# Issuing the state products of retention between the two products of the feed-forward

### What is the reference?

```python
ln_x = layer_norm(x, ln1_g[i], ln1_b[i])
q, k, v, xo = split(ln_x @ proj_w[i] + proj_b[i], 4)
scores = einsum('bhld,bhmd->bhlm', q, k) * D            # D[n, m] = gamma ** (n - m), n >= m
ret = einsum('bhlm,bhmd->bhld', scores, v)
x = x + (ret * silu(xo)) @ reto_w[i] + reto_b[i]
h = layer_norm(x, ln2_g[i], ln2_b[i])
x = x + gelu(h @ ffn1_w[i] + ffn1_b[i]) @ ffn2_w[i] + ffn2_b[i]
```

### Which lines change?

`retention(t)` is cut in two. `earlier_tokens(t)` holds the products with state and half state; for tiles 0 to 2 it is issued after the last of the first feed-forward products and before the second ones. For tile 3 it is issued just before that tile's `retention`, ahead of its wait for `masked`. The first product of a tile opens the bank (`start=True`) for tiles 0 and 3 alone, where every tile did before.

```diff
-                def retention(t):
+                def earlier_tokens(t):
+
                     if t == 0:
                         if r.past():
                             pe.wait_ge(res1, r.count(2, 0))
-
                         if r.past(PHASES):
                             pe.wait_ge(state_ok, r.count(1, 1 - PHASES))
-                        pe.wait_ge(vx_ok, r.count(1, 1))
                         pe.wait_ge(half_ok, r.count(1, 1))
                         pe.wait_ge(qd_ok, r.count(1, 1))
-                    pe.wait_ge(masked, r.count(TILES, t + 1))
-
                     dst = F[0] if t == TILES - 1 else RET
-
+                    opens = t in (0, TILES - 1)
                     for g in range(QUAD):
                         nc.tensor.matmul(dst[quad(g), t * P:(t + 1) * P], state[quad(g), ly, st, t, :],
-                                         qd[quad(g), t, :], start=True, stop=False, skip_group_check=True)
+                                         qd[quad(g), t, :], start=opens, stop=False, skip_group_check=True)
                     for g in range(QUAD):
                         nc.tensor.matmul(dst[quad(g), t * P + HALF:(t + 1) * P], half_state[quad(g), t, :],
                                          qd[quad(g), t, HALF:P], start=False, stop=False, skip_group_check=True)
+
+                def retention(t):
+                    if t == 0:
+                        pe.wait_ge(vx_ok, r.count(1, 1))
+                    pe.wait_ge(masked, r.count(TILES, t + 1))
+                    dst = F[0] if t == TILES - 1 else RET
                     for c in range(CHUNKS):
...
                 if has_f:
                     ffn1([2])
                     ffn1([3])
+                if has_r:
+                    for t in range(TILES - 1):
+                        earlier_tokens(t)
+                if has_f:
                     for t in range(TILES):
                         ffn2(t)
...
                 if has_r:
-                    retention(3)
+                    earlier_tokens(TILES - 1)
+                    retention(TILES - 1)
```

### What does the profiler show before the change?

How to read it: one execution, slowest core, us unless ns; L and a number is a source line. 1 busy time by engine, 2 the same in 40 slices (tenths; PEclk the granted TensorE clock), 3 DMA queues, 4 the chain that set the end, 5 groups by cost and what they waited for, 6 DMA issues and landing times.

```text
span 835.7 us, 34704 instructions
## 1 busy us (share of the span) xinstructions
PE 740.8 (89%) x15040; PEld 619.7 (74%) x15040; DVE 675.8 (81%) x2197; ACT 422.7 (51%) x946; POOL 347.2 (42%) x356
## 2 busy tenths in 40 slices
PE   4899998999899999999999899899989899999973
PEld 3778777878777777777778777777877777777762
DVE  6777688887988887787997879888798887978756
ACT  2355664455456443565454456545546545456610
POOL 6412234442634344253452534444263443526341
PEclk9799999999999998999999999999999999999996
DMA  4010000010000100001000100000000000000000
GB/s 156 3 29 3 2 3 3 4 27 3 28 2 3 28 3 27 3 2 28 18 12 3 28 3 28 3 2 28 3 29 3 2 29 2 28 3 15 2 15 25
DMA packets 19479, 13.34 MB, mean 16 GB/s; under 512 B 768, under 2 KB 18560, under 8 KB 19328
## 3 DMA queue, kind: packets, MB, share of 16 engines
q1 hardware_dynamic: 17600, 9.54, 3.8%
q10 hardware_dynamic: 1728, 1.59, 0.6%
HBM read 6.93 MB, written 4.19 MB: 13 GB/s over the span
## 4 chain that ended last, share of the span: by engine, by line
PE 61%; DVE 21%; ACT 9%; issue 7%; POOL 2%; DMA 1%; DVEq 0%; ACTq 0%; POOLq 0%
PE F L457 15%; PE R L416 15%; DVE Z L669 7%; ACT hid L597 5%; PE RET L446 4%; PE F L295 4%; ACT z_h L531 3%; PE RET L437 3%; DVE kx L787 3%; PE F L303 3%; PE R L299 3%; PE R L303 2%; PE F L299 2%; PE F L296 2%; DVE S L821 2%
## 5 line engine op out<-in xcount | busy, mean ns | idle before, releaser
L997 POOL TENSOR_TENSOR rs<-vv,power 128x4 f32<-128x4 f32 (+1 forms) x144 | 124.8, 892 | 423.0 <-DVE vv L675 352.9
L582 ACT COPY vx<-vt 32x128 f32<-32x128 f32 x512 | 150.7, 294 | 8.1 <-DVE hbias L720 2.5
L457 PEld LDWEIGHTS F<-w,hid 128*128 128x128 f32 x1024 | 118.5, 194 | 39.3 <-ACT hid L597 39.3
L457 PE MATMUL F<-w,hid 128*128 128x128 f32 x1024 | 124.6, 281 | 24.9 <-ACT hid L597 24.9
L416 PEld LDWEIGHTS R<-q_in,kx 32*128 32x128 f32 x4096 | 122.7, 189 | 27.1 <-issue 20.8
L531 ACT ACTIVATE z_h<-F 128x512 fp32r<-128x512 f32 x64 | 37.9, 593 | 204.2 <-PE F L303 204.2
L416 PE MATMUL R<-q_in,kx 32*128 32x64 f32 (+1 forms) x4096 | 129.1, 274 | 11.3 <-DVE half_state L803 8.9
L597 ACT ACTIVATE hid<-F,f1bias 128x512 f32<-128x512 f32 x128 | 84.5, 685 | 80.0 <-PE F L299 79.7
L821 DVE TENSOR_TENSOR S<-R,con 128x768 f32<-128x768 f32 x128 | 116.6, 953 | 6.2 <-PE R L416 6.0
L993 POOL TENSOR_TENSOR X<-X,row 128x512 f32<-128x512 f32 x64 | 82.2, 1285 | 23.0 <-DVE Z L669 23.0
L669 DVE TENSOR_SCALAR Z<-X,mv,rs 128x128 f32<-128x128 f32 x192 | 67.8, 414 | 5.0 <-POOL rs L997 0.5
(11 more groups left out here) (110 smaller groups left out, 1378.7 us busy)
## 6 DMA issues: line engine op xcount, KB each, us to landing
xin<-x_dram SPq DMA_DIRECT2D x16, 256.0 KB, 3.4
out_dram<-OUT SPq DMA_DIRECT2D x16, 256.0 KB, 2.4
w<-ffn_w_dram ACTq DMA_DIRECT2D x2, 512.0 KB, 7.3
wp<-proj_w_dram ACTq DMA_DIRECT2D x1, 512.0 KB, 4.9
row<-rows_dram SPq DMA_DIRECT2D x1, 512.0 KB, 9.2
con<-consts_dram SPq DMA_DIRECT2D x1, 418.0 KB, 5.3
wo_in<-reto_w_dram SPq DMA_DIRECT2D x1, 128.0 KB, 6.2
ws_in<-sign_w_dram SPq DMA_DIRECT2D x1, 64.0 KB, 6.7
```

The costliest lines, as they stand in the source:

```text
L457: mm = nc.tensor.matmul(F2[:, t * P:(t + 1) * P], hid[:, c, t, :], w2[:, fly, c, :], start=(c == 0), stop=(c == HC - 1), skip_group_check= ...
L582: ins = nc.scalar.copy(vx[j * CHUNK:(j + 1) * CHUNK, :, c, :, j * DH:(j + 1) * DH], v[:, :, :, j, :])
L997: nc.gpsimd.tensor_tensor(dst, src, power[:, 0:dst.shape[1]], ALU.pow).then_inc(done, 1)
```

### What were the times without the change?

| | before |
|---|---|
| time, median of 3 | 841.04 us |
| the profiled execution: its time, its span | 837.45 us, 835.7 us |
| TensorE matmul (PE) busy | 740.8 us, 89% |
| VectorE (DVE) busy | 675.8 us, 81% |
| ScalarE (ACT) busy | 422.7 us, 51% |
| GpSimd (POOL) busy | 347.2 us, 42% |
| chain that ended last | PE 61%, DVE 21%, ACT 9%, issue 7% |
| PE idle before L457 (second ffn products), 32 times | 24.9 us, for ACT's `hid` |

### What did the forecast say?

The prediction took VectorE's chain from the second products to Z1 to set the pace in 20 of 32 turns. It summed +8.8 us for later starts and -1.5 us for the other 12, about 7 over 841: 848 us, range 838 to 855.

### Faster or slower?

The edit cost 1.8% of the run time.

The changed kernel takes 856.75 us (median of 4 executions, 855.89 to 858.33) against 841.68 us before: ratio 1.0178, interval 1.0129 to 1.0227. It is slower, by some 15 us, and lies above the predicted range. Medians here are over all executions of a kernel; ratios leave out those that took over 1.5% longer than the fastest of the same kernel.

What follows compares the result with a forecast made beforehand.

Steps and rivals of the forecast that it cites:

- shorter retention only lengthens a wait: TensorE ahead of the Z1 transposes: in 20 turns retention's saving brings nothing, while the turns cost 20 x 0.44 = 8.8 us more.
- the slot ahead of the second feed-forward products would fill, and these start later: TensorE's free 0.94 us slot takes tiles 0 to 2, 1.38 us; second products start and end about 0.44 us later.
- VectorE's chain starts at the end of the second products and holds its length: VectorE runs unbroken from the second products through residual, statistics, two masks and Z1; the chain gets 0.44 us later.
- the later start costs 8.8 us: In 20 turns where TensorE's Z1 transposes wait for VectorE, each turn costs 0.44 us more, 8.8 us in all.
- the turns in which TensorE came last give 1 to 2 us in all: Other 12 turns, 0.66 us of room before the Z1 transposes: at most 0.22 us to win each, 1 to 2 us in all.
- the right sign: Whole kernel: forecast slower, about 7 us over 841; slower by over 0.5% was given a chance of 0.62.

### Why was the prediction wrong?

**The step that failed: "shorter retention only lengthens a wait"**, that is, the longer standstill of TensorE ahead of the Z1 transposes was priced at nothing. It costs clock, and this is the main cause of the measured loss. In the turn looked at, TensorE waited 2.30 us there instead of 1.18, and the granted clock that followed was 0.50, that is 1.2 GHz instead of 2.4, for some 3.4 us: four transposes took 1.12 us instead of 0.66. Three such low stretches fall in four turns, and those four turns took 102.46 us; with the same order and the clock at 1.00 throughout they took 98.83 us. So each low stretch costs (102.46 - 98.83) / 3 = 1.2 us. Between 100 and 800 us the changed kernel has nineteen of them and the kernel before two, one of these twice as long. Set against turns of the same kind at the full clock, the nineteen cost 23.5 us and the two 4.0 us: 19.5 us more, where the profiled executions differ by 18.4 us (854.1 against 835.7).

The cause was tested in both directions. With all of the change kept and one to five products of no use put ahead of the wait for Z1 in each turn, the transposes came no earlier, but the mean clock rose from 0.945 to 0.977 and the time fell from 856.75 to 835.13 us, from 1.0178 to 0.9946 of the kernel before. The same kind of filling in the kernel before changed nothing (0.9989, interval 0.9962 to 1.0017). The other way round, with the moved products left out altogether, so that nothing starts later and TensorE has a tenth less to do, the kernel was slower than before (1.0053, interval 1.0017 to 1.0089) at a clock of 0.942.

**That the slot ahead of the second feed-forward products would fill, and these start later,** was right, but the shift was too large: 0.27 us a turn, not 0.44. The three tiles were priced at 0.46 us each, from a tile followed by other work; back to back they took 1.12 us together, not 1.38.

**That VectorE's chain starts at the end of the second products and holds its length** was right. From the start of the second products to the Z1 transposes it was 10.73 us before and 10.71 us after. What was taken out of retention came back as waiting: all waits ahead of these transposes went from 19.3 to 54.1 us.

**That the later start costs 8.8 us** was nearly right by luck, 20 turns at 0.44 us: it is there in nearly every turn, at 0.27 us, some 8 us. Issuing the products early while also keeping them in their old place, which has the later start but no longer standstill, cost about 8 us (1.0094 of before). With only two tiles moved nothing starts later, and four turns at the full clock took 97.63 us instead of 98.83.

**That the turns in which TensorE came last give 1 to 2 us in all** was too small. In the turn that the prediction had looked at, the transposes came 9.26 us after the start of the second products (459.32 - 450.06) instead of 9.87: 0.6 us gained against 0.27 us lost, where at most 0.2 us net had been forecast. Eleven turns gained 0.2 to 1.3 us each in this way, 7.5 us in all, or some 4.5 us net of their later starts.

Without the clock the change is therefore nearly even, some 8 us lost and 7.5 us gained, and not 7 us slower. The traces at the full clock agree: four turns took 98.83 us against 98.30 before. So do executions of equal clock on one chip: with the filling 832.8 to 836.6 us (clock 0.975 to 0.980), the kernel before 833.6 to 838.2 us (0.976 to 0.979). That the forecast of 848 us had the right sign is luck: nearly all of the measured loss is from a term that it did not have.

What the clock does is also in the Trainium skill, "TensorE: Matmul & The Clock Gate", section "HAM oscillation — how this bites in real kernels": a wait between bursts of matmuls sends TensorE back to half rate in each round of a loop, so that the price is paid again each time. The trace agrees in kind, with 0.50 granted at 435.2 to 438.5 us right behind a wait of 2.30 us, and again in the turns after. The section's example waits 3 to 5 us for DMA; here the wait is shorter and for another engine.

What stays open is when exactly a standstill costs the clock. With two tiles moved, a standstill of 2.23 us ended at the full clock in one turn (0.66 us for the transposes), and the clock fell seven times between 100 and 800 us instead of nineteen. And seven of the nineteen low stretches of the changed kernel began not with the standstill but in dense work, some 2.3 us behind two short waits of 0.44 and 0.67 us. Both low stretches of the kernel before and all three of the filled one are in that place too; why there were more of them in the changed kernel is not shown.

### What carries over to other kernels?

An engine's wait that "costs nothing" because another engine sets the pace can still cost when the engine is TensorE: look at the granted clock of the stretch behind the wait, and at the duration of the same instruction there. A page's clock row in 40 slices can hide this; compare the mean clocks and then windows a few us long. Before work is taken out of a stretch where TensorE already waits, ask whether that work is what keeps the clock up: in this kernel two tiles moved, or three with products of no use in the gap, took 0.994 to 0.995 of the time of before, and three without them 1.018.

Compare kernels at an equal clock before you judge an order of work. With three tiles moved the new order was worth nothing at an equal clock. With two, which fit the free slot, it was worth some 10 us (831.5 to 833.8 us against 842.0 to 844.5 us), of which about half was lost again to a clock that fell more often.

### What did the runs show of the hardware that was not expected?

With a tenth of TensorE's products left out the kernel ran longer: 13,504 instead of 15,040 products, 844.72 us against 840.19 us.

The changed kernel's four turns are 102.4 us long from 245 us on, and the low stretches come back at the same place in them: the clock was 0.50 in each of the windows below.
```profile
537.60:540.90 3.30, 3.23 (x14) 3.13 (x15) 2.02 (x7) 0.60 (x1) 0.00 (x0) 0.50 0.00 0
640.00:643.30 3.30, 3.23 (x14) 3.13 (x15) 2.02 (x7) 0.60 (x1) 0.00 (x0) 0.50 0.00 0
742.40:745.70 3.30, 3.24 (x14) 3.15 (x15) 2.02 (x7) 0.60 (x1) 0.00 (x0) 0.50 0.00 0
```
They are 102.4 us apart, as is the one at 435.2 us. Between 100 and 800 us the kernel before has two low stretches, the one with filling three, the one with two tiles moved seven. With the products left out there are fifteen, and there some four turns took 102.4 us too. Why the low stretches keep their place from four turns to the next, and whether that is why three tiles lose where two don't, was not tested.
